# A fused FFN, windowed attention and FFN block: the second x tile loaded ahead of the weights, the values' stores and loads moved from SyncE's queue to ScalarE's

## The chip, the cores and the metric

The kernel runs on the 8 cores of one Trainium2 chip. Each core computes one of the 8 batch entries, with all weights on every core, and no core talks to another. The metric is the device time in microseconds of the slowest core; lower is better. The times of before are three runs of the same program.

## The reference

For each batch entry, x has 1024 tokens of 256 channels. Three residual steps follow each other, each on a layernorm of x without scale and shift:

```
x = x + 0.5 * ffn(layernorm(x))
x = x + attention(layernorm(x))
x = x + 0.5 * ffn(layernorm(x))

ffn(y):        y_prev = y shifted by one token
               r = sigmoid((mu_r*y + (1-mu_r)*y_prev) @ W_r.T)
               k = relu((mu_k*y + (1-mu_k)*y_prev) @ W_k.T) ** 2
               return r * (k @ W_v.T)

attention(y):  q, k, v = y @ qkv_w.T + qkv_b        (16 heads of 16 channels)
               for each offset o of 40 (0 to 32, 48, 64, 96, 128, 192, 256, 384):
                   logit[o] = (q . k[token - o]) / 4 * (1 + q . scale_embed[o]) + pos_bias[o]
               p = softmax over the 40 offsets (offsets before token 0 masked)
               out = sum over o of p[o] * v[token - o], times a gain per head
               return (out * sigmoid(y @ gate_w.T + gate_b)) @ out_w.T + out_b
```

All of it is in 32-bit floats.

## The kernel before, in words

The 1024 tokens are 8 tiles of 128. Every tile t goes through the first FFN (parts named f0_...), the attention, and the second FFN (f1_...). The work is cut into some 60 kinds of parts, each for 8 tiles, and each part belongs to one engine. A table, `PLACES`, gives each part of each tile a number; `order` (L157) sorts an engine's parts by these numbers, and each engine then runs its own list strictly in that order. Nothing is started by the numbers themselves: an engine goes on when the semaphores that a part waits for have come. So what decides is only the order on each engine.

The parts that matter here, by engine:

- SyncE (L310 on) issues DMAs. First the inputs: x of tile 0 (L314, `load_x(0)`), `first` (identity and the mixing factors, L317), the k and r weights of the FFN together (`w3[:, 0:2]`, L318, 512 KB), x of tile 1 (`load_x(1)`), the v weights (L320), x of tiles 2 and 3, x of tiles 4 to 7, the attention's weights, and zeros for the scratch areas in DRAM. Then, in the order of the table: `store_scores` (L371, scores to DRAM), `load_near` (L379, the same scores back in a skewed pattern, which makes diagonals to columns), `store_values` (L337, V of a tile to DRAM, L339), `load_moved` (L342, V shifted by 96, 64 and 48 tokens from DRAM into a ring of 4, L352 and L355), `load_windows` (L358, probabilities from DRAM into a window of keys) and `store_out` (L388).
- `load_moved(t)` waits for the store of the values t to have landed, for the loads of tile t-2, and for `fpv` of tile t-3, which frees the place in the ring. `far_values` (fpv, on GpSimd) waits for these loads.
- ScalarE normalizes (f0_norm, a_norm, L654 and L686), scales the transposed tile (`other`, L666), applies the FFN's activations (f0_act, f1_act: relu L675, tanh L677, square L680), copies q, k and the expanded keys kbd (L719), the gate, the scores to SBUF (`ssb`, L749), the far scores (`fsb`, `flg`), takes the exponent (L770), and stores the probabilities to DRAM on a queue of its own (`store_probabilities`, L772).
- VectorE computes the statistics (L408), mixes a tile with its shifted copy (f0_mix, L439), ends an FFN (f0_end, L448 and L451), and does the softmax (mult L486, bias L496, mx L502, sub L510, sum L517, rcp L523, p L528), the sum of the far values (ftok, L535, L537, L539), the gated output (L546) and the residual (x_att, L553).
- GpSimd computes the reciprocal deviation (f0_nrm, L572 and L574), the far products (prod, L597), the far values (fpv, L610), and fills some zeros (`zero`).
- PE: transposes (T, L798), the k and r products of an FFN (`ffn_kr`: L820 and L823), its v products (L834), q, k, v and gate (L840, L861), near scores (L883 to L889), q with the scale embedding (qs, L902), far scores (L914), their transpose (farT, L922), the attention's outputs (pv: L938, L944, L950), and the projection (out, L963). Products with zeros (`warm_up`, L974) keep PE at work at the start: nine first, and six behind the transposes of tiles 0 and 1.

Only one tile of `psX`, the place in PSUM for transposes, is in use at a time: a transpose waits until the tile before it was read by ScalarE and VectorE. `ffn_kr(0, 0)` waits for both weights together (`wkr_loaded`).

In the text a part is named with its tile: kr 0 is f0_kr of tile 0, pv 7 the outputs of tile 7. An FFN part without f0 or f1 is of the first FFN.

## Time and profile before

| | us |
|---|---|
| median of 3 runs | 188.53 |
| lowest and highest run | 187.25, 190.74 |
| profiled execution | 181.61 |
| its span on the slowest core (core 2) | 179.8 |
| spans of the 8 cores | 175.6 to 179.8 |

The profiled execution is one run of the same program with the profiler on; its span goes from the first to the last instruction of the slowest core. All rows below come from this execution. A row of a timeline has the start in us from the span's start, how long the merged instructions took from the first start to the last end, the engine, the source line, the operation, what is written and read, and how many instructions were merged; in brackets stands how long the engine had been idle and what released it. PE counts two matmul records for one 32-bit product. SPq and ACTq are the sequencers of SyncE and ScalarE issuing a DMA.

### The profile page before, as it was taken

What the parts mean: (1) busy time and instruction counts of PE and PEld (TensorE: products, weight loads), DVE (VectorE), ACT (ScalarE), POOL (GpSimd) and SP (SyncE); (2) the same over time, 40 slices, a digit from 0 to 9 for tenths busy, and PEclk for the clock granted to TensorE, in tenths of its full rate; (3) what the DMA queues carried; (4) which work ended last, traced back from release to release, by engine and by line L of the source; (5) the groups of instructions that cost most, each with busy time, mean ns of one, the idle gap of its engine ahead of it and who ended that gap; (6) DMA issues with size and microseconds to landing.
All of it is one profiled execution on the core that took longest, in us unless ns stands there. A gap on an engine that the chain in (4) does not pass through costs nothing.

```text
span 179.8 us, 4558 instructions; the slowest of 8 cores (175.6 to 179.8 us)
## 1 busy us (share of the span) xinstructions
PE 153.9 (86%) x1658; PEld 117.3 (65%) x1658; DVE 131.4 (73%) x294; ACT 100.1 (56%) x281; POOL 108.5 (60%) x116
## 2 busy tenths in 40 slices
PE   7849896999999768999598899999759499899992
PEld 7739774997878636667376658647427465669771
DVE  6074596833785798898799965999995599597443
ACT  2322967699764589438249346746571252164940
POOL 7142059598929939935999987599967003631100
PEclk9999999999999996999999999999988999999999
DMA  5998220002424947692976778647969557421011
GB/s 111 155 374 311 106 108 14 0 0 103 143 86 165 172 42 233 165 156 72 185 241 176 88 217 171 60 168 176 210 132 121 142 165 109 120 84 33 0 58 58
DMA packets 46237, 23.51 MB, mean 131 GB/s; under 512 B 35944, under 2 KB 41672, under 8 KB 46088
## 3 DMA queue, kind: packets, MB, share of 16 engines
q1 hardware_dynamic: 12296, 21.07, 40.5%
q10 hardware_dynamic: 33920, 2.16, 14.1%
q8 instruction: 13, 0.21, 0.5%
q14 instruction: 8, 0.07, 0.1%
HBM read 13.49 MB, written 9.73 MB: 129 GB/s over the span
## 4 chain that ended last, share of the span: by engine, by line
PE 50%; DMA 15%; DVE 14%; ACT 8%; issue 7%; SPq 2%; POOL 1%; ACTq 0%; DVEq 0%; POOLq 0%
DMA scores<-ssb 7%; PE psQ L840 6%; PE psK L834 5%; PE psK L820 5%; PE psV L944 5%; PE psK L823 4%; DMA lg<-scores 4%; DMA X<-x 4%; PE psV L861 3%; PE psF L914 3%; PE psV L840 3%; PE psX L798 3%; PE psS L902 2%; PE psQ L963 2%; PE psS L889 2%
## 5 line engine op out<-in xcount | busy, mean ns | idle before, releaser
L597 POOL TENSOR_TENSOR prod<-kT,qT 128x512 f32<-128x512 f32 (+1 forms) x24 | 37.8, 1605 | 11.6 <-ACT qT L702 4.7
L610 POOL TENSOR_TENSOR fpv<-Vm,ex 128x512 f32<-128x512 f32 x16 | 18.9, 1200 | 16.3 <-DVE ftok L539 16.3
L572 POOL TENSOR_TENSOR f_rstd<-f_mv,mhalf 128x1 f32<-128x1 f32 x16 | 11.1, 697 | 25.5 <-DVE f_mv L412 25.5
L666 ACT ACTIVATE other<-psX,nmu 128x128 f32<-128x128 f32 x64 | 18.3, 373 | 5.6 <-PE psX L798 5.5
L719 ACT ACTIVATE kbd<-kT,few_sb 128x256 f32<-128x256 f32 x32 | 18.7, 769 | 0.2
L820 PE MATMUL psK<-xk,w 128*128 128x128 f32 x128 | 18.1, 287 | 0.0
L654 ACT ACTIVATE f_xn<-X,f_shift,f_rstd 128x256 f32<-128x256 f32 x16 | 9.7, 605 | 14.9 <-POOL f_shift L574 14.9
L439 DVE SCALAR_TENSOR_TENSOR xk<-psX,first_sb,other 128x128 f32<-128x128 f32 x32 | 9.7, 344 | 11.0 <-ACT other L666 10.9
L944 PE MATMUL psV<-pk,vp 128*32 128x128 f32 x256 | 17.5, 399 | 0.0
L834 PE MATMUL psK<-w,ka 128*128 128x256 f32 x64 | 16.6, 384 | 1.0 <-ACT ka L680 1.0
L820 PEld LDWEIGHTS psK<-xk,w 128*128 128x128 f32 x128 | 16.6, 200 | 1.0 <-issue 0.7
L823 PE MATMUL psK<-w,xr 128*128 128x256 f32 x64 | 16.6, 382 | 0.0
L840 PE MATMUL psQ<-a_xT,w 128*128 128x128 f32 x128 | 16.0, 278 | 0.6 <-DVE X L553 0.6
L840 PEld LDWEIGHTS psQ<-a_xT,w 128*128 128x128 f32 x128 | 14.9, 192 | 1.5 <-issue 1.4
L610 POOL TENSOR_TENSOR fpv<-V,ex 128x768 f32<-128x768 f32 x8 | 13.7, 1715 | 0.0
L834 PEld LDWEIGHTS psK<-w,ka 128*128 128x128 f32 x64 | 11.4, 190 | 3.5 <-ACT th L677 2.1
L675 ACT ACTIVATE kr<-psK 128x256 f32<-128x256 f32 x16 | 6.4, 398 | 12.8 <-PE psK L823 12.8
L798 PE MATMUL psX<-first_sb,f_xn 128*128 128x128 f32 x32 | 6.9, 299 | 6.9 <-ACT f_xn L654 5.8
L749 ACT ACTIVATE ssb<-psS 128x512 f32<-128x512 f32 x16 | 8.7, 599 | 7.1 <-PE psS L889 7.0
L486 DVE SCALAR_TENSOR_TENSOR lg<-psS,lg 128x320 f32<-128x320 f32 x16 | 7.1, 484 | 6.8 <-DMA lg<-scores 5.4
L823 PEld LDWEIGHTS psK<-w,xr 128*128 128x128 f32 x64 | 11.2, 195 | 0.8
L770 ACT ACTIVATE ex<-ex 128x640 f32<-128x640 f32 x8 | 6.0, 746 | 10.2 <-DVE ex L510 10.2
(85 smaller groups left out, 364.0 us busy)
## 6 DMA issues: line engine op xcount, KB each, us to landing
scores<-ssb SPq DMA_DIRECT2D x8, 512.0 KB, 2.9
pk<-probabilities SPq DMA_DIRECT2D x24, 128.0 KB, 2.9
lg<-scores SPq DMA_DIRECT2D x32, 66.0 KB, 2.2
probabilities<-ex ACTq DMA_DIRECT2D x8, 264.0 KB, 6.2
Vm<-values SPq DMA_DIRECT2D x8, 256.0 KB, 3.0
w<-w_qkvg SPq DMA_DIRECT2D x1, 1024.0 KB, 10.7
probabilities<-pk SPq DMA_DIRECT2D x2, 512.0 KB
values<-V SPq DMA_DIRECT2D x8, 128.0 KB, 2.7
```

What stands on the lines that cost most here:

```text
L439: last = nc.vector.scalar_tensor_tensor(dst[:, f, t % 2, ch, :], psX[:, 0, ch * P:(ch + 1) * P], mu[:, ch:ch + 1], other[:, i, ch, t * P:( ...
L572: nc.gpsimd.tensor_tensor(rstd, mv[:, 1:2], mhalf[:, :], ALU.pow).then_inc(S[who + "_rstd"], 1)
L597: last = nc.gpsimd.tensor_tensor(prod[:, :, k:k + n, :], keys, qT[:, t % 2, :, :].unsqueeze(2) .to_broadcast([P, DC, n, P]), ALU.mult)
L610: last = nc.gpsimd.tensor_tensor(fpv[:, k:k + n, :].rearrange("p o (h d) -> p o h d", d=HD), src.rearrange("p o (h d) -> p o h d", d=HD), ...
L666: last = nc.scalar.activation(other[:, i, ch, 1 + t * P:1 + (t + 1) * P], psX[:, 0, ch * P:(ch + 1) * P], ACT.Copy, scale=nmu[:, i, ch:ch ...
L719: last = nc.scalar.activation(kbd[:, t % 2, :, :, h], kT[:, :, PAD + t * P:PAD + (t + 1) * P], ACT.Copy, scale=mask4[:, h:h + 1])
L798: last = nc.tensor.transpose(psX[:, 0, ch * P:(ch + 1) * P], x[:, ch * P:(ch + 1) * P], ident)
L820: nc.tensor.matmul(psK[:, t % 2, 0, e * P:(e + 1) * P], wk[:, ch, e * P:(e + 1) * P], xk[:, f, par, ch, :], start=(ch == 0), stop=(ch == D ...
L823: last = nc.tensor.matmul(psK[:, t % 2, 1, :], xr[:, f, par, ch, :], wr[:, ch, :], start=(ch == 0), stop=(ch == DC - 1))
L834: last = nc.tensor.matmul(psK[:, t % 2, 0, :], ka[:, f, t % 2, ch, :], wv[:, ch, :], start=(ch == 0), stop=(ch == DC - 1))
L840: last = nc.tensor.matmul(dst, w4[:, ch, col:col + P], a_xT[:, t % 2, ch, :], start=(ch == 0), stop=(ch == DC - 1))
L944: nc.tensor.matmul(psV[rows_out, ch, :], vp[:, t % 3, g, a, :], pk[:, t % 2, :, 2 * g + a], start=False, stop=False, skip_group_check=True)
```

## The change

Four things change:

- SyncE issues x of tile 1 before the FFN weights, and the k and the r weights as two DMAs of 256 KB with a semaphore each. PE waits for the k weights ahead of the k products and for the r weights ahead of the r products.
- `store_values` and `load_moved` are now issued by ScalarE, on its own queue, with the same waits.
- The warm-up products are 11 at the start (9 before), 7 behind the transpose of tile 0 (6) and 2 behind that of tile 1 (6).
- The whole table of places has new numbers, so the order on all engines is new.

```diff
@@ SyncE
             load_x(0)
             sp.dma_start(first[:, :], c["first"]).then_inc(S["first_loaded"], 16)
-            sp.dma_start(w3[:, 0:2, :, :], c["w_ffn"][:, 0:2, :, :]).then_inc(S["wkr_loaded"], 16)
             load_x(1)
+            sp.dma_start(w3[:, 0, :, :], c["w_ffn"][:, 0, :, :]).then_inc(S["wk_loaded"], 16)
+            sp.dma_start(w3[:, 1, :, :], c["w_ffn"][:, 1, :, :]).then_inc(S["wr_loaded"], 16)
             sp.dma_start(w3[:, 2, :, :], c["w_ffn"][:, 2, :, :]).then_inc(S["wv_loaded"], 16)
...
-            parts = {"vstore": store_values, "vload": load_moved, "pload": load_windows,
+            parts = {"pload": load_windows,
                      "sstore": store_scores, "near": load_near, "f1_store": store_out}
@@ ScalarE
+            def store_values(t):
+                act.wait_ge(S["v_ready"], t + 1)
+                nc.scalar.dma_start(v_dram[VPAD + t * P:VPAD + (t + 1) * P, :], V[:, PADT + t, :])\
+                    .then_inc(S[f"v_stored{t % 2}"], 16)
+
+            def load_moved(t):
+                par = t % 2
+                act.wait_ge(S[f"v_stored{par}"], by_parity(t))
+                if t == 0:
+                    act.wait_ge(S["dram_zeros"], 16 * 5)
+                wait(act, S[f"v_moved{par}"], MOVED_LOADS * (by_parity(t) - 16))
+                wait(act, S["fpv"], t - RING + 2)
...
-            parts = {"pstore": store_probabilities, "a_norm": att_norm, ...
+            parts = {"vstore": store_values, "vload": load_moved, "pstore": store_probabilities, "a_norm": att_norm, ...
@@ PE
-                    pe.wait_ge(S["wkr_loaded"], 16)
+                    pe.wait_ge(S["wk_loaded"], 16)
                 (the k products)
+                if t == 0:
+                    pe.wait_ge(S["wr_loaded"], 16)
                 (the r products)
...
-            warm_up(9)
+            warm_up(11)
...
                 if part == "f0_T" and t < 2:
-                    warm_up(6)
+                    warm_up(7 if t == 0 else 2)
```

What the new table makes of the orders, in the places that the text speaks of:

```
VectorE, start    before: stats0 stats1 mix0 stats2 stats3 stats4 mix1 mix2 end0
                  after:  stats0 stats1 mix0 mix1 stats2 stats3 end0 stats4 mix2
PE, start         before: T0 T1 kr0 T2 kr1 v0 T3 kr2 v1 v2 T4 kr3 a_T0 T5 qk0 vg0 v3 a_T1 kr4 T6 qk1
                  after:  T0 T1 kr0 kr1 v0 T2 T3 kr2 v1 T4 v2 kr3 a_T0 T5 qk0 v3 a_T1 vg0 T6 kr4 qk1
ScalarE, tile 1   before: q2 a_xT3 k2 gate1 ssb1 exp0 f0_act6 fsb1 pstore0
                  after:  q2 k2 vstore0 vstore1 gate1 vload0 ssb1 a_norm3 fsb1 f0_act6 exp0 flg1 a_xT3 a_norm4 vstore2 pstore0
PE, tile 1        before: scores1 far1 vg2 kr7 qs1 qk3 farT1
                  after:  far1 scores1 farT1 vg2 a_T3 qs1 qk3
ScalarE, tile 5   before: vp3 pstore3 gate5 ssb5
                  after:  vload3 vstore4 kbd5 a_xT6 a_norm7 pstore3 ssb5
PE, tile 7        before: vg6 f1_T0 qk7 scores6 far6 qs6 pv3 farT6 vg7 out3 f1_T1 scores7 f1_kr0 far7
                  after:  scores6 out2 f1_T0 qs5 vg6 qk7 far6 pv3 farT6 out3 f1_kr0 vg7 qs6 scores7 far7 f1_T1
ScalarE, tile 7   before: kbd7 pstore5 ssb7 f1_xT1 exp6 fsb7 f1_norm2 f1_act0 gate7 f1_xT2 pstore6
                  after:  kbd7 vp4 flg6 vload5 vp5 vstore6 f1_act0 pstore5 ssb7 fsb7 f1_norm2 f1_xT1 gate7 exp6 vload6
                          vstore7 f1_norm3 flg7 f1_xT2 vload7 pstore6
VectorE, tile 7   before: mult7 bias7 mx7 x_att4 sub7 f1_end0 sum7 rcp7 p7 at5 ftok6
                  after:  mult7 bias7 x_att4 mx7 f1_end0 sub7 ftok6 sum7 rcp7 p7 at5
PE behind pv7     both:   f1_T5 f1_v3 out7 f1_kr4 f1_T6 f1_kr5 f1_v4 f1_T7 f1_v5 f1_kr6 f1_kr7 f1_v6 f1_v7
```

## Rows read from the trace of the kernel before

**Rows 1.** Busy time by stretch, core 2 (PE, PEld, DVE, ACT, POOL, granted clock, DMA share, GB/s):

```profile
0.00:15.00 15.00, 10.46 (x46) 9.90 (x47) 7.21 (x28) 5.25 (x12) 6.84 (x16) 1.00 0.81 229
...
sum 179.80, PE 153.90 PEld 117.28 DVE 131.41 ACT 100.08 POOL 108.49; mean PE 12.82 PEld 9.77 DVE 10.95 ACT 8.34 POOL 9.04
```

**Rows 2.** The timeline of the start, core 2:

```profile
2.10 0.43 SPq L314 DMA_DIRECT2D X<-x  x1
...
3.39 0.43 DVE L408 BATCH_NORM_STATS2 f_st<-X 128x6 f32<-128x256 f32 x1 [0.24 <-DMA X<-x]
...
6.53 2.77 PE L974 MATMUL psF<-still 128*128 128x128 f32 x12
6.78 1.14 ACT L666 ACTIVATE other<-psX,nmu 128x128 f32<-128x128 f32 x4 [0.84 <-PE psX L798]
...
9.44 0.43 DVE L408 BATCH_NORM_STATS2 f_st<-X 128x6 f32<-128x256 f32 x1 [5.07 <-DMA X<-x]
...
11.97 0.69 PE L798 MATMUL psX<-first_sb,f_xn 128*128 128x128 f32 x2 [2.67 <-ACT f_xn L654]
...
15.01 1.92 PE L820 MATMUL psK<-xk,w 128*128 128x128 f32 x8
...
17.75 0.38 PE L798 MATMUL psX<-first_sb,f_xn 128*128 128x128 f32 x2
...
19.73 1.03 PE L834 MATMUL psK<-w,ka 128*128 128x256 f32 x4
...
30.13 1.95 PE L840 MATMUL psQ<-a_xT,w 128*128 128x128 f32 x16
```

**Rows 3.** Spans and mean granted clock of two cores:

```profile
core 1: 179.5 us, clock 0.981
...
core 4: 176.1 us, clock 0.990
```

**Rows 4.** PE's timeline, the first kr products on core 1, then on core 4:

```profile
15.73 1.69 PE L820 MATMUL psK<-xk,w 128*128 128x128 f32 x8
...
13.22 1.26 PE L820 MATMUL psK<-xk,w 128*128 128x128 f32 x8
```

**Rows 5.** Waits of SyncE's queue (us in total, times, longest us):

```profile
SPq L376 <- ACT ssb L749: 57.7, 8, 28.6
...
SPq L352 <- DMA values<-V: 3.9, 1, 3.9
```

**Rows 6.** The instructions on the values in DRAM (ns min/median/max of one issue):

```profile
L339 SPq DMA_DIRECT2D values<-V x8: 320/426/1156, 43.4 to 139.3; - x8
L352 SPq DMA_DIRECT2D Vm<-values x8: 382/386/453, 48.0 to 143.7; - x8
L355 SPq DMA_DIRECT2D Vm<-values x8: 467/507/829, 48.4 to 144.1; - x8
...
DMA to landing us min/median/max: 1.7/3.0/7.1
```

**Rows 7.** Timeline: store of probabilities, store of scores, their load; tiles 5, 7:

```profile
98.87 0.37 ACTq L779 DMA_DIRECT2D probabilities<-ex  x1
...
102.19 0.34 SPq L376 DMA_DIRECT2D scores<-ssb  x1
...
105.78 1.72 SPq L385 DMA_DIRECT2D lg<-scores  x4
...
124.80 0.40 ACTq L779 DMA_DIRECT2D probabilities<-ex  x1
...
127.21 0.33 SPq L376 DMA_DIRECT2D scores<-ssb  x1
...
134.35 2.59 SPq L385 DMA_DIRECT2D lg<-scores  x4
```

**Rows 8.** Timeline of VectorE and PE at the last tile:

```profile
150.47 0.42 DVE L539 TENSOR_TENSOR ftok<-fpv 128x256 f32<-128x256 f32 x1
...
158.64 0.27 PE L938 MATMUL psV<-first_sb,ftok 128*128 128x128 f32 x1
```

More of the change, by code:

```diff
@@ L110 @@
-    "scores": (36.321, 50.830, 65.133, 70.072, 86.140, 95.848, 109.732, 124.878),
-    "far": (36.944, 51.850, 60.988, 69.809, 88.907, 98.447, 110.087, 126.487),
-    "gate": (37.454, 52.961, 65.849, 70.282, 86.167, 97.940, 111.706, 131.116),
-    "ssb": (38.402, 53.225, 62.517, 75.736, 84.933, 100.771, 109.696, 124.128),
-    "fsb": (39.295, 54.966, 64.125, 71.688, 89.063, 102.501, 110.854, 126.524),
-    "farT": (39.364, 59.483, 65.907, 75.095, 91.628, 105.262, 119.887, 130.418),
-    "flg": (41.101, 58.859, 66.846, 79.537, 90.661, 102.885, 117.750, 134.165),
@@ L124 @@
-    "exp": (54.013, 63.884, 77.180, 90.636, 100.979, 114.723, 126.409, 135.605),
-    "sum": (55.221, 66.313, 77.696, 91.893, 101.264, 119.405, 127.391, 139.062),
-    "rcp": (55.603, 69.388, 80.578, 94.351, 101.379, 120.415, 127.534, 139.324),
-    "pstore": (56.148, 74.844, 82.697, 96.953, 107.682, 121.967, 131.812, 139.461),
-    "p": (57.423, 69.947, 83.549, 94.519, 103.502, 121.160, 130.848, 140.992),
-    "vp": (60.637, 80.984, 82.451, 95.506, 110.453, 116.643, 135.694, 138.840),
-    "ftok": (63.890, 77.367, 91.538, 108.604, 117.302, 131.440, 143.151, 152.870),
@@ new lines @@
+    "zero": (-0.844,),
[6 rows of a table added]
+    "a_nrm": (15.673, 16.795, 40.119, 51.381, 54.276, 67.613, 75.268, 89.327),
+    "a_stats": (16.579, 21.106, 26.175, 35.911, 51.277, 52.770, 70.366, 86.891),
+    "ob": (17.342, 43.078, 44.655, 53.616, 79.743, 129.493, 159.816, 163.859),
+    "a_norm": (20.870, 29.374, 38.925, 49.733, 55.696, 67.180, 76.447, 95.334),
+    "a_T": (23.033, 28.892, 40.913, 50.520, 57.046, 68.793, 78.223, 102.136),
+    "a_xT": (25.757, 30.622, 43.607, 53.923, 58.281, 72.813, 94.768, 105.690),
@@ new lines @@
+    "qk": (26.704, 33.612, 42.611, 56.659, 67.794, 85.583, 98.219, 112.241),
+    "prod": (26.937, 47.251, 51.600, 73.018, 76.424, 95.360, 110.597, 117.208),
[4 rows of a table added]
+    "kbd": (32.187, 44.958, 56.546, 65.365, 80.327, 93.334, 101.895, 115.443),
+    "vp": (32.462, 72.979, 82.360, 86.188, 115.796, 116.430, 138.539, 149.932),
+    "scores": (33.997, 48.513, 58.240, 69.901, 83.627, 96.652, 102.916, 123.195),
+    "sstore": (35.139, 52.173, 62.979, 75.979, 85.595, 104.300, 107.743, 124.784),
+    "ssb": (37.114, 48.478, 59.499, 73.363, 84.499, 96.023, 108.440, 121.008),
@@ new lines @@
+    "gate": (38.230, 47.721, 57.981, 73.122, 81.889, 97.364, 112.673, 125.619),
+    "far": (39.490, 47.069, 58.003, 76.019, 83.185, 96.985, 113.805, 124.558),
+    "qs": (40.604, 54.261, 65.405, 73.905, 85.253, 109.236, 122.329, 126.723),
+    "farT": (41.538, 49.364, 62.059, 78.689, 86.566, 98.276, 115.231, 131.822),
+    "fsb": (42.106, 49.860, 63.932, 79.878, 84.813, 96.969, 111.059, 122.329),
+    "flg": (42.865, 53.345, 64.471, 79.988, 91.919, 98.132, 116.416, 131.907),
+    "near": (43.429, 60.640, 64.327, 80.204, 92.256, 104.773, 111.587, 130.864),
@@ new lines @@
+    "exp": (50.521, 61.155, 73.395, 86.773, 99.129, 113.133, 126.148, 143.501),
+    "sum": (51.879, 64.900, 75.910, 91.508, 99.845, 118.033, 128.739, 143.257),
+    "rcp": (53.143, 67.970, 79.870, 94.232, 100.543, 118.329, 129.358, 144.544),
+    "p": (53.890, 68.764, 80.398, 94.418, 102.465, 120.325, 130.051, 145.214),
+    "pstore": (56.121, 72.471, 80.745, 95.575, 110.010, 120.923, 135.599, 145.233),
+    "ftok": (63.711, 75.324, 90.372, 111.471, 122.087, 130.808, 143.184, 151.315),
+    "fpv": (68.635, 73.581, 79.945, 98.748, 112.846, 122.253, 138.532, 151.120),
@@ L147 @@
+    "pload": (72.727, 77.737, 101.433, 106.832, 117.140, 140.933, 144.822, 154.327),
+    "pv": (76.320, 84.439, 101.503, 114.288, 126.800, 141.105, 145.067, 153.816),
+    "at": (78.308, 93.229, 104.236, 118.108, 135.749, 145.747, 150.443, 157.326),
+    "x_att": (81.822, 96.407, 105.138, 121.306, 140.824, 151.392, 155.728, 159.259),
+    "out": (82.627, 96.599, 104.652, 116.835, 134.835, 146.873, 152.889, 157.098),
[11 rows of a table added]
 }
```

61 lines of the change are left out of this document (15 added, 46 removed), and 49 rows, old and new, of the table PLACES.

## The prediction

> **What bounds the kernel now.** I read the engines' sums first, then the start instruction by instruction, then the same place on other cores, the queues' waits, and the last tile. PE is busy 153.90 of 179.80 us and ScalarE 100.08; PE is the nearest to a bound, but in the first 15 us it has only 10.46, much of it warm-up [rows 1]. What can be won lies in this start and in the gaps of later tiles.
>
> The start [rows 2]: statistics of tile 0 begin at 3.39. x of tile 1 is issued at 2.10, behind the 512 KB of k and r weights, and VectorE stands until 9.44 for it. From there to its transpose are 2.5 us (11.97); six warm-up products follow (2.77 for such six at 6.53), and only at 15.01 does the first product pass (kr 0) begin. Its own input could long be there: `other` of tile 0 ends at 7.92, but the mixing stands on VectorE behind the statistics of tile 1. The wait for tile 1 delays tile 0.
>
> Does this reach the end? The eight cores make the test: on core 4 the first kr pass starts at 13.22 and its span is 176.1; on core 1 it is 15.73 and 179.5 [rows 3, 4]. 2.5 us later at the start go with 3.4 us at the end. Two pairs prove no slope, but nothing between absorbs the delay.
>
> SyncE's queue: it stands 57.7 us for ScalarE's scores, eight times in eight [rows 5]. It is always there before the scores are; the values' stores and loads in its queue thus delay no store of scores. Their one stall, 3.9 us for a landing of values, stands late, ahead of the loads of tile 6's probabilities.
>
> **The change part by part.** *x of tile 1 third.* Its issue moves one slot up, to about 1.65, and 194 KB instead of 706 KB are ahead of it. Tile 0 was used 2.67 us after its issue (it is issued first, at 0.72, and used at 3.39 [rows 2]). The same gives 4.3; I bound it by 4.3 and the old 9.44 less 0.45 (nothing gained but the slot), and take 4.6, near tile 0's row, since nothing large lies ahead. ScalarE then normalises tile 1 behind `other` of tile 0, done by 8.6. PE: eleven warm-ups instead of nine (0.93 us more) reach tile 0's transpose without a gap; seven behind it cost 3.2 (at 2.77 for six) and end at 9.9; transpose 0.5, two more warm-ups 0.9, kr 0 at 11.3. The mixing of tile 0 is over by 9.2. So kr 0 comes 3.7 us earlier.
>
> This doesn't pass on whole. The new order does kr 0, kr 1 and v 0 before the transpose of tile 2; in the old one kr 1 and v 0 come behind it, up to 20.8 (19.73 and 1.03), 2.8 us [rows 2]. The transpose thus comes at 11.3 + 2.7 (kr 0, 15.01 to 17.75) + 2.8 = 16.8, against 17.75: 0.9 gained. From it to the attention's first projection (qk 0, 30.13) were 12.4 us; 2.8 of PE work are taken out of them, but PE also waits there for mixing and activations, which stay. Bounds: 0 and 2.8; I take 1.5, about half. Together 2.4.
>
> *TensorE's clock.* The granted clock shows 1.00 for 0 to 15 us [rows 1], but the durations say more: twelve warm-up records of 128 columns take 2.77 at 6.53, 0.23 each, and v 0's four of 256 columns take 1.03 at 19.73, 0.13 for 128. The first is the lower of the two levels (1.2 GHz), the second the upper (2.4 GHz). kr 0, eight in 1.92, lies between. Ahead of the rise PE stood still from 9.3 to 11.97. The new order has no such gap. If the rise comes by 7, the seven warm-ups are short, tile 1's transpose waits for the mixing (9.2), kr 0 starts near 10.0 and takes 2.0 instead of 2.7: 2.1 us more by qk 0, so 4.5. Bounds 2.4 and 4.5; I take the middle, 3.4.
>
> The Trainium skill (TensorE: Matmul & The Clock Gate, Part 1: The HAM clock gate) has the clock rise after sustained work, at a point that varies from run to run; by that rule 4.5 would come out on some cores and 2.4 on others. The trace agrees: on this core the warm-ups at 6.53 are still at the lower level after work from 1.04 on with one pause.
>
> *k and r weights apart.* One issue more (0.43) on SyncE at the start. Cover: the weights' two halves are used at 11.3 and 12.3, behind 450 and 706 KB; the 706 KB of before were in by 9.44 (tile 1 behind them had landed). 0; without that cover, up to 0.5.
>
> *Stores and loads to ScalarE.* SyncE loses 24 issues, ScalarE gains them: 8 x (0.43 + 0.39 + 0.51) = 10.6 us of issuing [rows 6]. ScalarE is busy 100.1 of 179.8 and idle mostly where it waits for PE or VectorE; its own store shows 0.40 [rows 7], so 0.40 x 24 = 9.6 is the other figure. What counts is where a wait is queued. Load 0 waits for store 0, two entries ahead (store 1 and gate 1, 0.4 + 0.5): landing 3.0 (1.7 to 7.1, [rows 6]) leaves 2.1 us in which the scores of tile 1, a_norm 3 and fsb 1 stand behind it, and PE's farT 1, which now comes directly after the scores, waits for fsb 1. Load 7 stands three entries behind store 7, ahead of the store of tile 6's probabilities. The waits for ring places (fpv, three tiles back) were over long before. Bounds of the part: 0 (ScalarE idles there anyway) and 2.1 + 10.6 = 12.7; below nothing, -3.9, if the one stall of SyncE was on the path. I take +0.6: the loads 1 to 6 have eight or more entries between store and load, so only load 0 can bind, and ScalarE's idle time is near.
>
> The Trainium skill (DMA: Bandwidth & Descriptors, Issuing engines are not separate DMA queues) says that queues of different engines run on the same 16 DMA engines and that splitting them saves only sequencer time. By that, this part can gain at most what SyncE's issuing costs on the path, which is nothing in seven tiles: the sum would be the same. Its trace side is the next part.
>
> *The order written anew.* All five engines' orders move. The place that I can price is the last tile. The end hangs on pv 7 (158.64 [rows 8]): what PE does behind it is the same list in both orders, 21.2 us to the span's end. pv 7 waits for a chain from the scores of tile 7. In the new order f1_kr 0 stands before these scores and one transpose (0.38) behind them; a kr pass takes 2.1 at the upper level (its products are sixteen times 128 columns, at the 0.13 of v 0): +1.7. In VectorE's order ftok 6 (about 2.1 us, an estimate from its last addition, 0.42 at 150.47 for 256 of 1536 elements [rows 8]) now stands between exponent and sum of tile 7, and f1_end 0 ahead of the subtraction: 0.85 for two operations of 0.42. The exponent covers part of it: +2.1 on the chain. Against this, the store of scores 7 took 7.1 us (127.21 to 134.35), issued 2.4 behind a store of probabilities; scores 5, issued 3.3 behind one, took 3.6 [rows 7]. In the new order f1_act 0 and then vg 7 and qs 6 lie between that store and scores 7, so the gap is about 4, an estimate, and the landing about 3.4: -3.7. Sum +0.1. Other tiles change their gaps both ways (tile 5's store now follows directly behind one: +3.5, tile 4's and 6's are clear): 0, with -3 and +3 as bounds from these same rows.
>
> *The slowest core.* The kernel is timed by it. The spread of x 1's arrival (2.5 us of start between cores 4 and 1, [rows 4]) goes; x 2 and 3 keep theirs. Core 2 is late by 1.8 of that (15.01 against 13.22), and the 3.7 above already holds most of it: bounds 0 and 1.5, I take 0.7.
>
> Sum: -3.4 + 0 + 0.6 + 0.1 + 0 - 0.7 = -3.4. The profiled execution took 181.6 (span 179.8) and goes to 178.2. The median of the runs shown is 188.53, 6.9 above; the sum doesn't depend on where that comes from, so I carry the difference: 188.5 - 3.4 = 185.1, 1.8% less. A measurement of this kernel can tell about 2% (3.8 us) from no change.
>
> **The rivals.**
> *A, more than the sum:* the clock rises before kr 0 (-4.5), the spread goes fully (-1.5), the last tile's store is clear and load 0 costs nothing: -6.0, 182.5. For it: the whole start is a chain of waits; cores 1 and 4 give more than one for one. Against: x 2 and 3 now land just before they are used.
> *B, the gain is given back:* the last tile's store of scores meets another transfer and stays at 7.1, so the -3.7 falls away and the longer chain (+1.7 + 2.1) stays: -3.4 + 3.7 = +0.3, 188.8. For it: transfers collide in this kernel as orders fall. Against: the larger gap.
> *C, slower:* ScalarE's in-order queue becomes the cycle's bound. Place: between k t and exp t of each tile. The three issues of a tile (0.43 + 0.39 + 0.51 = 1.33 us) come on the chain from scores to scores in the seven tiles from 43 to 127: 9.3 - 3.4 = +5.9, 194.4. It makes the kernel slower at all from 0.49 us a tile on (3.4 / 7), and by over 2% from 1.03. For it: scores wait behind these issues in tiles 1 and 5. Against: ScalarE is idle for 44%.
> *D, it does nothing:* tile 1 lands no earlier, since all loads share the engines: 0, 188.5. Against: tile 0's row.
>
> **Chances.** Forecast 0.42 (185.1, own range 183 to 187: 0.17 below the 2% line, 0.25 within); A 0.27, all faster; B and D together 0.17 (0.14 within, 0.03 slower); C 0.14 (0.11 slower, 0.03 within). So faster by over 2% 0.44, within 2% 0.42, slower 0.14. The range reaches down through most of A, 181, and up through B, 190; C's upper part is left out.
>
> **What would show it.** Right: statistics of tile 1 before 5.5, kr 0 between 10 and 11.5, qk 0 between 25.6 and 27.7; no stall of ScalarE at loads 1 to 6; scores' store 7 under 5 us; pv 7 some 3.4 earlier. Wrong: statistics of tile 1 still near 9; qk 0 as before; ScalarE idle ahead of a load more than once; the gap in the start's gain closing tile by tile from 60 us on.

## The result and the profile after

The change took 187.38 us (median of 20 runs, 184.58 to 191.96), the kernel before 185.94 beside it (20 runs, 181.40 to 196.63). The ratio is 1.0147, 95% interval 1.0076 to 1.0219: 1.5% slower, where 1.8% faster was forecast. The ratios in this document compare fast runs alone, those in which neither half of the chip was longer at a lower clock (e1 below has none, so its ratio is weak evidence). The medians of all runs differ by 0.8%. The profiled execution took 188.9.

The spans and granted clocks of its cores (two of the eight):

```profile
core 2: 187.1 us, clock 0.897
...
core 5: 178.3 us, clock 0.990
```

Core 5 has the clock that core 4 of before had (0.990, 176.1 us [rows 3]). These two are compared below: at the same clock the change is 2.2 us longer. More runs say the same: of the change's 20 runs and the 74 runs of before that were taken beside the experiments below, the cores with a clock of 0.985 or more have spans of 177.9 (4 cores) and 176.0 us (35). So the order of the work costs about 2 us by itself. Over all cores of these runs the mean span is 182.5 against 180.4 and the mean clock 0.940 against 0.957. What the lower clock adds isn't separated: among cores at 0.93 to 0.95 the change's are no longer than before's (182.4 for 19 cores, 183.8 for 74).

Up to kr 0 the start came as forecast (timeline, core 5, answering to [rows 2]):

```profile
1.63 0.42 SPq L314 DMA_DIRECT2D X<-x  x1
...
4.64 0.43 DVE L388 BATCH_NORM_STATS2 f_st<-X 128x6 f32<-128x256 f32 x1 [0.38 <-DMA X<-x]
...
6.13 1.73 PE L977 MATMUL psF<-still 128*128 128x128 f32 x14
...
9.48 1.06 PE L821 MATMUL psK<-xk,w 128*128 128x128 f32 x8
...
17.35 0.41 PE L799 MATMUL psX<-first_sb,f_xn 128*128 128x128 f32 x2 [2.65 <-DVE xr L419]
...
25.31 1.95 PE L843 MATMUL psQ<-a_xT,w 128*128 128x128 f32 x16
```

Statistics of tile 1 begin at 4.64 (forecast 4.6), the seven warm-up products are already at the upper level (14 records in 1.73, 0.12 each; the same on all eight cores), and kr 0 starts at 9.48, on the other cores at up to 11.1. Then the transpose of tile 2 waits 2.65 us for the mixing of tile 1, again on all cores. qk 0 comes at 25.31; over the eight cores it is 2.0 earlier (28.9 to 26.9). The table follows the tiles, in us from the span's start, each read from the timelines of SyncE, VectorE, ScalarE and PE:

| | before, core 4 | after, core 5 | difference |
|---|---|---|---|
| qk 0 | 27.56 | 25.31 | -2.25 |
| store of scores 0 | 40.45 | 36.25 | -4.2 |
| store of scores 1 | 51.58 | 50.23 | -1.35 |
| store of scores 2 | 63.81 | 60.98 | -2.8 |
| store of scores 3 | 73.90 | 73.95 | 0.0 |
| near load 6 | 115.95 | 114.22 | -1.7 |
| mult 6 | 120.05 | 124.89 | +4.8 |
| store of probabilities 6 | 130.65 | 137.49 | +6.8 |
| store of scores 7 | 124.97 | 128.33 | +3.4 |
| mult 7 | 137.61 | 137.75 | +0.1 |
| store of probabilities 7 | 144.90 | 146.88 | +2.0 |
| pv 7 | 155.00 | 157.27 | +2.3 |

The lead is gone by tile 3, and only part of it in stalls. Ahead of qk 0 both orders have the same work on PE, so 2.25 is what the start gained on these cores. The 4.2 at scores 0 holds 1.95 more, which is no gain: before runs kr 5 and T 7 ahead of scores 0, the change behind them. The stretch from the first product of scores 0 to that of scores 3, in three windows each, core 4 of before and core 5 of the change (sums; the first number is the length in us):

```profile
sum 33.48, PE 29.03 PEld 21.88 DVE 25.33 ACT 24.38 POOL 26.29; mean PE 9.68 PEld 7.29 DVE 8.44 ACT 8.13 POOL 8.76
sum 37.72, PE 31.73 PEld 25.08 DVE 27.87 ACT 24.16 POOL 29.76; mean PE 10.58 PEld 8.36 DVE 9.29 ACT 8.05 POOL 9.92
```

The stretch is 4.2 us longer. PE works 2.7 more in it (kr 5, T 7 and qk 4 more, far 3 less) and stands 1.5 more (6.0 against 4.45). From scores 0 to scores 1 alone it takes 13.98 instead of 11.04 us, and PE is busy throughout in both. So of the 2.25 gained at qk 0, some 0.75 went into work that the new order runs ahead of scores 3, and 1.5 into waits.

Two of these stalls, PE's timeline of core 5:

```profile
51.02 0.44 PE L925 MATMUL psF<-first_sb,fsb 128*128 128x128 f32 x2 [1.94 <-ACT fsb L736]
...
58.54 0.31 PE L886 MATMUL psS<-kbd,qT 64*32 64x128 f32 x2 [1.17 <-ACT kbd L699]
```

The larger loss is in tile 6 (PE's timeline, core 5):

```profile
115.61 0.30 PE L941 MATMUL psV<-first_sb,ftok 128*128 128x128 f32 x1 [2.15 <-ACT gate L708]
...
119.46 1.13 PE L966 MATMUL psQ<-wo,at 128*128 128x256 f32 x4 [0.16 <-DVE at L526]
120.42 1.05 PE L821 MATMUL psK<-xk,w 128*128 128x128 f32 x8
...
123.05 1.05 PE L843 MATMUL psV<-a_xT,w 128*128 128x128 f32 x8
124.03 0.81 PE L905 MATMUL psS<-few_sb,qT 64*128 64x160 f32 x8
125.92 0.31 PE L886 MATMUL psS<-kbd,qT 64*32 64x128 f32 x2 [1.08 <-DVE lg L466]
```

The near load of tile 6 is issued at 114.22. But qs 6, the other input of mult 6, stands in the new order behind pv 3, farT 6, out 3, f1_kr 0 and vg 7, and so behind a stall of 2.15 us; in before it ran ahead of pv 3 (PE, core 4 of before):

```profile
113.33 0.81 PE L902 MATMUL psS<-few_sb,qT 64*128 64x160 f32 x8 [0.27 <-ACT ssb L749]
```

Scores 7 wait for mult 6 in turn. VectorE and the stores there (two timelines of core 5):

```profile
124.89 0.89 DVE L466 SCALAR_TENSOR_TENSOR lg<-psS,lg 128x320 f32<-128x320 f32 x2 [0.35 <-PE psS L905]
```

```profile
108.02 0.38 ACTq L759 DMA_DIRECT2D probabilities<-ex  x1
...
108.23 0.36 SPq L356 DMA_DIRECT2D scores<-ssb  x1
...
114.22 1.70 SPq L365 DMA_DIRECT2D lg<-scores  x4
...
122.86 0.38 ACTq L759 DMA_DIRECT2D probabilities<-ex  x1
...
128.33 0.34 SPq L356 DMA_DIRECT2D scores<-ssb  x1
131.28 1.73 SPq L365 DMA_DIRECT2D lg<-scores  x4
...
136.18 0.38 ACTq L777 DMA_DIRECT2D Vm<-values  x1
136.58 0.81 ACTq L780 DMA_DIRECT2D Vm<-values  x1
137.49 0.40 ACTq L759 DMA_DIRECT2D probabilities<-ex  x1
```

These answer to [rows 7]. Scores 7 land clear of other stores, in 2.95 us (6.7 on core 4 of before). Scores 6 are stored 0.2 us behind a store of probabilities and take 6.0. And load 7 of the values holds ScalarE's queue until 136.18, with the probabilities of tile 6 behind it.

Both places lie on the chain that ended last on this core (followed back from the last instruction through what released each step; start and us):

```profile
124.10 0.77 PE psS L905 x8
...
124.89 0.04 DVE lg L466
...
132.13 4.03 DMA values<-V
136.18 0.38 ACTq L777
...
137.49 5.76 DMA probabilities<-ex
...
144.99 2.45 DMA pk_before<-probabilities
...
147.64 0.30 PE psV L941
...
157.27 0.30 PE psV L941
```

It runs from qs 6 over the softmax of tile 6 to the store of the values 7, for whose landing load 7 waits; then to the store of probabilities 6, their loads, pv 6 (147.64) and, with PE hardly idle, pv 7 (157.27). Scores 7 and the softmax of tile 7 aren't on it. On all eight cores the chain passes qs 6. The landing of the probabilities of tile 6 is on it on four (cores 2 to 5); on the others it goes on over PE, ScalarE and VectorE, on core 0 over the softmax of tile 7. On core 4 of before it goes through the stores of scores 6 and 7 and the softmax of tile 7.

### The profile page after: what moved, and what is told of

Its sections match the earlier page's. It is cut to its first block, busy times and chain, and to the rows that moved or that the text cites. A ratio compares the mean times of both kernels' runs of the same rounds, so it can differ in the third digit from the quotient of the medians.

```text
span 187.1 us, 4555 instructions; the slowest of 8 cores (178.3 to 187.1 us)
## 1 busy us (share of the span) xinstructions
PE 160.5 (86%) x1656; PEld 122.7 (66%) x1656; DVE 135.4 (72%) x294; ACT 100.6 (54%) x281; POOL 106.8 (57%) x116
## 4 chain that ended last, share of the span: by engine, by line
PE 61%; DMA 12%; ACT 8%; DVE 8%; issue 5%; SPq 2%; ACTq 1%; POOL 0%; DVEq 0%; POOLq 0%
PE psK L837 8%; PE psQ L843 8%; PE psK L821 7%; PE psK L826 7%; PE psV L947 4%; DMA probabilities<-ex 4%; PE psV L864 4%; PE psV L843 4%; PE psQ L966 4%; PE psF L917 3%; DMA X<-x 3%; PE psX L799 3%; DMA scores<-ssb 2%; PE psS L892 2%; PE psS L905 2%
## 5 line engine op out<-in xcount | busy, mean ns | idle before, releaser
L577 POOL TENSOR_TENSOR prod<-kT,qT 128x512 f32<-128x512 f32 (+1 forms) x24 | 36.5, 1549 | 13.4 <-ACT kT L687 6.2
L590 POOL TENSOR_TENSOR fpv<-Vm,ex 128x512 f32<-128x512 f32 x16 | 17.7, 1126 | 23.2 <-DVE ftok L519 12.5
L552 POOL TENSOR_TENSOR f_rstd<-f_mv,mhalf 128x1 f32<-128x1 f32 x16 | 9.9, 619 | 20.1 <-DVE f_mv L392 20.1
L837 PE MATMUL psK<-w,ka 128*128 128x256 f32 x64 | 19.4, 432 | 1.9 <-ACT ka L660 1.8
L826 PE MATMUL psK<-w,xr 128*128 128x256 f32 x64 | 18.7, 421 | 0.0
L843 PEld LDWEIGHTS psQ<-a_xT,w 128*128 128x128 f32 x128 | 16.5, 207 | 1.1 <-issue 0.8
L843 PE MATMUL psQ<-a_xT,w 128*128 128x128 f32 x128 | 17.2, 292 | 0.0
L837 PEld LDWEIGHTS psK<-w,ka 128*128 128x128 f32 x64 | 13.0, 216 | 4.7 <-ACT th L657 2.6
L428 DVE SCALAR_TENSOR_TENSOR rv<-th,psK 128x256 f32<-128x256 f32 x16 | 6.7, 416 | 7.7 <-PE psK L837 7.6
L497 DVE TENSOR_REDUCE sm<-ex 128x16 f32<-128x640 f32 x8 | 9.9, 1237 | 2.7 <-ACT ex L750 2.7
```

The source lines that it names most:

```text
L497: nc.vector.tensor_reduce(sm[:, :], ex[:, t % 2, :, :].rearrange("p o h -> p h o"), AX.X, ALU.add)\
L552: nc.gpsimd.tensor_tensor(rstd, mv[:, 1:2], mhalf[:, :], ALU.pow).then_inc(S[who + "_rstd"], 1)
L577: last = nc.gpsimd.tensor_tensor(prod[:, :, k:k + n, :], keys, qT[:, t % 2, :, :].unsqueeze(2) .to_broadcast([P, DC, n, P]), ALU.mult)
L590: last = nc.gpsimd.tensor_tensor(fpv[:, k:k + n, :].rearrange("p o (h d) -> p o h d", d=HD), src.rearrange("p o (h d) -> p o h d", d=HD), ...
L826: last = nc.tensor.matmul(psK[:, t % 2, 1, :], xr[:, f, par, ch, :], wr[:, ch, :], start=(ch == 0), stop=(ch == DC - 1))
L837: last = nc.tensor.matmul(psK[:, t % 2, 0, :], ka[:, f, t % 2, ch, :], wv[:, ch, :], start=(ch == 0), stop=(ch == DC - 1))
```

## The experiments

Each ratio is to the kernel before on the same chip. Milestones are means over the 8 cores of each profiled execution, with whatever clock these had. All kernels compute the whole reference. The ratios are of the slowest core and rest on few runs each. So the table gives beside them the mean of all cores' spans over all runs (us) and the mean granted clock, each with those of before on the same chip; for the change itself, before is the 74 runs named above.

| | mean span | before | mean clock | before |
|---|---|---|---|---|
| change | 182.5 | 180.4 | 0.940 | 0.957 |
| e1 | 182.7 | 180.7 | 0.947 | 0.956 |
| e2 | 183.5 | 180.7 | 0.956 | 0.956 |
| e3 | 191.7 | 180.7 | 0.924 | 0.956 |
| e4 | 189.6 | 180.7 | 0.918 | 0.956 |
| e5 | 181.7 | 179.8 | 0.950 | 0.966 |
| e6 | 183.4 | 179.8 | 0.962 | 0.966 |
| e7 | 180.5 | 179.8 | 0.966 | 0.966 |
| e8 | 181.3 | 179.8 | 0.963 | 0.966 |
| e9 | 181.0 | 180.5 | 0.951 | 0.953 |
| e10 | 182.0 | 180.5 | 0.953 | 0.953 |
| e11 | 183.5 | 180.5 | 0.946 | 0.953 |
| e12 | 182.4 | 180.5 | 0.948 | 0.953 |
| e13 | 180.7 | 179.9 | 0.963 | 0.963 |
| e14 | 180.3 | 179.9 | 0.961 | 0.963 |
| e15 | 188.4 | 179.9 | 0.935 | 0.963 |
| e16 | 184.7 | 179.9 | 0.949 | 0.963 |
| e17 | 182.8 | 181.1 | 0.930 | 0.946 |
| e18 | 182.3 | 181.1 | 0.930 | 0.946 |

**Parts of the change alone.**

Loads (e1): before, with the new load order, the two weight semaphores and the new warm-ups.

```diff
+            load_x(1)
+            sp.dma_start(w3[:, 0, :, :], ...).then_inc(S["wk_loaded"], 16)
+            sp.dma_start(w3[:, 1, :, :], ...).then_inc(S["wr_loaded"], 16)
-            warm_up(9) ... warm_up(6)
+            warm_up(11) ... warm_up(7 if t == 0 else 2)
```

> Before, with only the load order, the two weight semaphores and the warm-up counts (11, 7, 2) of the change; table of places and queues as before. Order theory (the new table loses in the middle and at the last tile what the start gains): statistics of tile 1 near 4.6, first kr products near 11, and 2 to 4 us less than before, ratio 0.98 to 0.99. ScalarE theory (issuing the values there costs the time): the same, 0.98 to 0.99. Clock theory (work packed more densely lowers the granted clock and gives the gain back): ratio near 1.00 with a mean granted clock 0.02 or more under before.

Measured 1.0357 (1.0233 to 1.0481), by the mean span only 1.1%; either way a loss, which none of the three theories had. qk 0 comes later, 30.4 instead of 28.9. kr 0 is early, but the old order then goes on with the transpose of tile 2, which waits for the mixing of tile 1 (PE, core 4):

```profile
10.50 1.06 PE L821 MATMUL psK<-xk,w 128*128 128x128 f32 x8
...
15.56 0.66 PE L799 MATMUL psX<-first_sb,f_xn 128*128 128x128 f32 x2 [3.13 <-DVE xr L440]
16.01 1.91 PE L821 MATMUL psK<-xk,w 128*128 128x128 f32 x8
```

Behind the gap of 3.13 us kr 1 takes 1.91 where kr 0 took 1.06: the clock has fallen back (granted 0.83 for 10 to 20 us, on the other cores 0.75 to 0.84; 1.00 on the same core of before).

Values (e2): before, with their stores and loads issued by ScalarE (`parts` as in the change, old table but for these two).

> Before, with only the values' stores and shifted loads issued by ScalarE, at the places that the change gives them; loads, warm-ups and all other places as before. Order theory: ratio 1.00, within 0.99 to 1.01. ScalarE theory: 1.02 to 1.03, ScalarE idle ahead of loads, the period between stores of scores longer than 12.0 us. Clock theory: 1.00.

1.0359 (1.0269 to 1.0448), at the same mean clock as before (0.956): the ScalarE theory's sign, with more than its 1.02 to 1.03 (1.6% by mean spans). On ScalarE's timeline of core 5 one load's issue takes 2.73 us and one 1.09, and what stands behind waits.

Order: before with the new table (e3); and the change with the values back on SyncE (e4).

> Before, with only the new table of places; values still issued by SyncE at the new places, old loads and warm-ups. Order theory: 1.02 to 1.04, the most of all, since the loss stands without the start's gain; first kr products near 13 to 15 and the store of scores 7 at 129 or later. ScalarE theory: 0.99 to 1.01. Clock theory: near 1.00 to 1.01 with the clock as before.

> The change with the values' stores and loads put back on SyncE, at the places of the new table. Order theory: as the whole change, 1.01 to 1.02. ScalarE theory: 0.98, the start's gain without ScalarE's cost. Clock theory: 1.01, clock as low as after the change.

1.0663 (1.0529 to 1.0797) for the table, the order theory's sign and more than its 1.02 to 1.04. The second took 196.76 against 187.24 beside it (medians). With the values on SyncE under this table the near load of tile 1 waits behind a store of values: from the store of scores 1 to it are 5.2 us, against 3.1 in the change. So the parts don't add. The values on ScalarE are worth about 4% in the new table (e4 against the change: 1.051 and 1.008 by medians, 1.049 and 1.012 by mean spans), while the old table loses by them. The new loads and warm-ups, a loss alone, gain 2.1 us of mean span in the new table (e3 191.7, e4 189.6).

The start's order too (e5): before, new loads, and the places of the first tiles' parts up to qk 0 from the new table.

> Before, with the new loads and warm-ups and, for the first FFN's parts ahead of qk 0 only, the new places (mix 1 ahead of the statistics of tile 2, kr 1 and v 0 ahead of T 2, and so on); the rest of the order and the queues as before. Order theory (the start's gain passes to the end if the middle keeps the old order): qk 0 two us or more earlier than before, store of scores 7 and the end earlier by the same 2 to 4 us, ratio 0.98 to 0.99. Clock theory (a start gained is given back by a lower granted clock later): qk 0 earlier by the same, but ratio 1.00 or more and mean clock of the cores under 0.95.

1.0330 (1.0247 to 1.0413). qk 0 is 1.2 earlier, and the store of scores 0 0.3 later than before. This isn't the order: between the two PE has the same list in both and no idle time. It is the clock, and the clock theory is the nearest here (mean 0.950 for 0.966). PE stands 2.65 us ahead of the transpose of tile 2 and 2.2 ahead of qk 0 (0.9 to 1.2 in the change), and qk 0 takes 2.9 to 3.5 us on all eight cores, for 1.95 on all cores of before and of the change. On core 3 it starts at 26.46 and takes 3.34, with a granted clock of 0.55 in that time.

So whether the old order would carry a lead on, e5 can't say; e11 and e13 below can.

**The last tiles.**

```diff
 e6: scores 7                 123.195 -> 120.0    (ahead of f1_kr 0)
 e7: ftok 6                   143.184 -> 146.0    (behind p 7)
     f1_end 0                 141.836 -> 142.9    (behind sub 7)
     store of probabilities 6 135.599 -> 133.3    (ahead of load 7)
 e8: e6 and ftok 6, f1_end 0 of e7, store of probabilities 4 110.010 -> 112.8
```

> The change, with one place altered: the near scores of tile 7 on PE ahead of f1_kr 0, vg 7 and qs 6 instead of behind them. Order theory (the last tile's chain starts late since these 5 us of PE work and the scaling of tile 6 lie ahead of scores 7): store of scores 7 3 to 5 us earlier, pv 7 and the end 2 to 4 us earlier than after the change, ratio to before 0.99 to 1.00. Queue theory (transfers of scores and probabilities collide wherever they are put): the store moves, but pv 7 doesn't, ratio 1.01 to 1.02.

> The change, with three places altered: on VectorE ftok 6 behind p 7 and f1_end 0 behind sub 7, as before; on ScalarE the store of tile 6's probabilities ahead of the shifted load 7 instead of behind it. Order theory: from the load of scores 7 to the store of its probabilities 2 us less (15.5 to about 13.3), the store of tile 6's probabilities 2 to 3 us earlier, the end 1 to 2 us earlier, ratio to before about 1.00 to 1.01. Queue theory: no change to the end, 1.015.

e6: 1.0394 (1.0257 to 1.0530). Scores 7 are stored 2.5 earlier, but the store takes 6.1 us instead of 3.6, so their near load goes out when it did (134.5 for 134.4), as the queue theory has it. And qs 6 now stands behind scores 7 on PE: mult 6 comes 2.0 later, pv 7 1.3. e7: 1.0226 (1.0145 to 1.0308), not told apart from the change by the time; in the trace the probabilities of tiles 6 and 7 are stored 1.8 and 1.2 earlier, pv 7 1.5, the order theory's direction, and the mean span is 0.4% over before's, for 1.2% in the change. e8, which joins them:

> The change, with both of these and the store of tile 4's probabilities moved from directly behind ssb 6 to behind gate 6, away from the store of scores 6. Order theory: the store of scores 6 lands in about 3 us instead of 6.5, the end 4 to 6 us earlier than after the change, ratio to before 0.98 to 0.99. Queue theory: 1.01.

1.0182 (1.0070 to 1.0294). The store of scores 6 lands in 4.1 us instead of 6.4, but pv 7 is where the change has it (160.95, 160.90), since mult 6 comes 2.4 later, as in e6.

**A control, and the loads again.**

> Nothing is changed in the kernel before: a control of the comparison itself, since each of the eight kernels so far was slower than before by 1.5 to 6.6%. If the comparison is even, the ratio is 1.00 (0.99 to 1.01) and mean clock and mean core span are those of the runs of before beside it. If a kernel in this place of the comparison is slower by itself, the ratio is 1.01 to 1.04, and the loss of the change (1.5%) says nothing.

The unchanged kernel (e9) took 188.55 (median of 8) beside 185.38 (median of 17), though its fastest run was 183.16 beside 182.59. So a median of eight runs can be 1.7% off by itself. Its mean span is 181.0 beside 180.5, 0.2% off. The change's 1.5% stands on its interval, on the spans at equal clock and on the traces.

> The kernel before with the new order of loads (x of tile 1 ahead, k and r weights apart), the warm-up products left at 9, 6 and 6. Theory Z (warm-ups): the loss of 3.6% of loads and warm-ups together comes from the four fewer products behind the transpose of tile 1, which leave PE idle and bring the clock down: ratio 1.00, mean clock as before, qk 0 at 28 or earlier. Theory G (gap): it comes from the earlier first pass itself, which leaves PE idle 3 us ahead of the transpose of tile 2 whatever the warm-ups are; six products instead of two put kr 0 later by 0.5 to 0.9 and shrink the gap by as much: ratio 1.03, mean clock 0.01 to 0.02 under that of before, qk 0 at 29 to 31.

This kernel (e10): 1.0084 (1.0007 to 1.0160), qk 0 at 29.1. It isn't decided. The ratio is near Z's and its interval doesn't meet that of e1, on another chip; by mean spans the two kernels lose much the same (0.8% and 1.1%). The mean clock is that of before, as Z has it; qk 0 lies where G has it, and on five of the eight cores the clock of 10 to 20 us is still 0.76 to 0.85.

Then fourteen more products with zeros in the gap behind kr 0 (e11):

```diff
+                if part == "f0_kr" and t == 0:
+                    warm_up(14)
```

> The kernel before with the new loads and warm-ups 11, 7 and 2 (as in the loads-only kernel, which took 1.036 of before), and fourteen more products with zeros behind kr 0, in the 3.1 us in which PE waits for the transpose of tile 2. Theory G (the clock falls back in this gap): kr 1 takes 1.0 to 1.2 instead of 1.9, the granted clock of 10 to 20 us is back at 0.95 or more, qk 0 comes 1.5 to 2.5 earlier than in the loads-only kernel (at 27.5 to 28.5), ratio 0.99 to 1.01. Theory W (too much work too early: whatever lifts PE's activity at the start is paid for with a lower clock later): the mean clock over the run stays 0.01 to 0.02 under that of before, ratio 1.03 or more, though qk 0 is early.

189.60 beside 185.38 (medians, no interval; the control had 188.55 there). PE, core 4:

```profile
11.98 3.29 PE L977 MATMUL psF<-still 128*128 128x128 f32 x28
15.16 0.41 PE L799 MATMUL psX<-first_sb,f_xn 128*128 128x128 f32 x2
15.40 1.06 PE L821 MATMUL psK<-xk,w 128*128 128x128 f32 x8
```

Theory G holds for its place: kr 1 takes 1.06, the granted clock from 10 to 50 us is 1.00 on all eight cores, qk 0 is 2.0 earlier than with the gap. Here the old order does carry the start's lead on, as far as scores 2: 0.5 us at qk 0 and at the stores of scores 0, 1 and 2 (in e13 0.8 at all four). It is lost at scores 3 (0.3 late; 0.1 early in e13). But theory G doesn't hold for the time: scores 4 come 5 us late. From the timelines of ScalarE, SyncE and VectorE on core 7:

```profile
83.20 0.38 ACTq L780 DMA_DIRECT2D probabilities<-ex  x1
...
83.31 2.51 SPq L386 DMA_DIRECT2D lg<-scores  x4
...
91.27 0.89 DVE L487 SCALAR_TENSOR_TENSOR lg<-psS,lg 128x320 f32<-128x320 f32 x2 [8.43 <-DMA lg<-scores]
```

The near load and the store of tile 2's probabilities go out within 0.1 us, and VectorE has the scores 8.0 us later. e13 shifts this one store:

```diff
 store_probabilities
+                if t == 2:
+                    act.wait_ge(S["near1"], NSUB * by_parity(3))
```

> The gap-filled kernel (before, new loads, fourteen warm-up products behind kr 0) with one wait more: the store of tile 2's probabilities waits until the near load of tile 3 has landed. Theory T (transfers collide: near load 3 takes 7.0 us there against 3.7 in before, because the store is issued within 0.4 us of it): near load 3 lands in 3.7 to 4.5 us, the scores of tile 4 are stored 2 to 3 us earlier than without the wait (93.2 on the mean of the cores, so 90.2 to 91.2), pv 7 likewise 2 to 3 earlier (162.7). Theory S (the load is slow for another reason, the clock or the load's own pattern): near load 3 still takes 6 us or more, scores 4 at 93, ratio as without the wait.

The same timelines of e13, core 7:

```profile
80.80 1.80 SPq L386 DMA_DIRECT2D lg<-scores  x4
...
85.05 0.37 ACTq L782 DMA_DIRECT2D probabilities<-ex  x1
...
85.07 0.91 DVE L487 SCALAR_TENSOR_TENSOR lg<-psS,lg 128x320 f32<-128x320 f32 x2 [3.45 <-DMA lg<-scores]
```

The load lands in 4.3 us here and in 3.9 on the mean (7.0 without the wait), scores 4 come 3.7 earlier, pv 7 2.3; 1.0035 (0.9969 to 1.0100), and by mean spans 0.4% over before where e11 has 1.6%. Theory T holds. Part is given back two steps on: the store of scores 4 now takes 5.8 instead of 3.4.

> The kernel before with one store of probabilities moved: that of tile 5, issued 1.7 us ahead of the store of scores 7 in before, goes behind f1_xT 2 on ScalarE and waits until the near load of tile 7 has landed. Theory T (transfers collide): the store of scores 7 lands in 3.0 to 4.0 us instead of 6.9, its near load in 3.8 to 4.5 instead of 6.0, so mult 7 comes 4.5 to 5 us earlier (139.2 to about 134.5); pv 7 gains 2 to 5 of it (156.8), since the probabilities of tiles 5 and 6 are then loaded 2 to 6 us later; ratio 0.975 to 0.99. Theory S (the transfers of the last tile are slow for another reason): the store still takes 6 us or more; ratio 1.00 to 1.03, later by the probabilities of tile 5.

In before, with the store of tile 5's probabilities behind the landing of near load 7 (e16): 1.0288 (1.0188 to 1.0387). The store of scores 7 took 4.7 instead of 6.9 and the near load landed within 3.8, the time to the store that waits for it; so far theory T. But mult 7 came 3.7 later, not 5 earlier. The held store holds ScalarE's whole list: on core 6 two stores of probabilities go out together from 135.76 on (two issues in 3.29 us), and `flg` 7, another input of mult 7, only at 139.66. The windows of tile 5 were loaded at 141.57, and pv 5 came 9.5 later. The collision was cheaper than its cure.

**Where the start's gain goes in the change.** e12 is e7 with farT 1 behind vg 2 and load 0 behind fsb 1, e14 is e7 with one number more, e15 moves scores 7 as well, e17 mult 6 and ftok 4:

```diff
 e14: qs 6      122.329 -> 114.0    (ahead of pv 3)
 e15: scores 7  123.195 -> 118.0    (ahead of f1_kr 0)
 e17: mult 6    122.340 -> 121.0, ftok 4 122.087 -> 127.6   (with e14)
```

> The change with the mended last tile (ftok 6 behind p 7, f1_end 0 behind sub 7, the store of tile 6's probabilities ahead of load 7: 1.023 to 1.8% slower before, 1.2 us less to p 7), and in tile 1 farT 1 behind vg 2 on PE and load 0 behind fsb 1 on ScalarE. Theory E (the start's 4 us are lost in tile 1, where PE stands 1.94 us for farT 1 and 1.17 ahead of scores 2): the stall of 1.94 goes, scores 2 to 4 are stored 1.5 to 3 us earlier than in the change, ratio 0.985 to 1.00. Theory F (the loss is spread, each stall has another behind it): the stall of farT goes, the next product waits instead, stores of scores 2 on within 0.7 of the change's, ratio 1.01 to 1.02.

The stall at farT 1 went (0.2 us is left), and scores 2 were stored at 62.5 instead of 62.7, and at 61.9 in e7, from which this kernel differs in these two places alone: theory F. Medians 189.65 beside 185.38 (control 188.55). The count above fits: of the 4.2 us that PE takes longer from scores 0 to scores 3, 2.7 are work and not waiting.

> The change with the mended last tile, and qs 6 ahead of pv 3 on PE, where before has it, and nothing else moved. Theory Q (the loss sits in tile 6: mult 6 waits for qs 6 behind 2.15 us of stall for pv 3, a kr pass and vg 7): from the near load of tile 6 to mult 6 takes 4 to 6 us instead of 10.2, the store of tile 6's probabilities comes 3 to 5 us earlier (137.8 to about 134), pv 7 1.5 to 4 earlier (159.4), ratio 0.98 to 1.00. Theory R (tile 6 isn't on the path: the end hangs on the scores of tile 7 behind f1_kr 0): probabilities 6 earlier, scores 7 at 130 to 131 and pv 7 within 0.7 of 159.4, ratio 1.01 to 1.02.

1.0013 (0.9941 to 1.0085), as before; by mean spans 0.2% over it. Against the change the probabilities of tile 6 are stored 3.3 earlier and pv 7 comes 2.7 earlier (160.9 to 158.2). Against e7, from which the move of qs 6 alone sets it apart, mult 6 comes 1.4 earlier, the probabilities 1.5, pv 7 1.2. Theory Q has the sign, each step smaller than it said: from near load 6 to mult 6 are still 8.3 us, for 4 to 6.

> e14 with scores 7 ahead of f1_kr 0 and vg 7 as well. If Q and R are both part of it (two chains to the end): scores 7 stored at 126 to 128 instead of 130.9, pv 7 1 to 3 us ahead of e14's, ratio 0.97 to 0.99. If moving scores 7 only brings it next to the store of tile 5's probabilities (as in e6, where the store of scores 7 took 6.1 us instead of 3.6): scores 7 stored 2 to 3 us earlier, but its near load within 1 us of e14's, ratio as e14.

1.0441 (1.0323 to 1.0560). Neither expectation. ScalarE's timeline of e15 (core 2):

```profile
130.51 0.38 ACT L655 ACTIVATE kr<-psK 128x256 f32<-128x256 f32 x1 [8.85 <-PE psK L826]
...
130.99 0.38 ACTq L759 DMA_DIRECT2D probabilities<-ex  x1
...
131.75 1.09 ACT L729 ACTIVATE ssb<-psS 128x512 f32<-128x512 f32 x2 [0.27 <-issue]
```

f1_act 0 stands on ScalarE ahead of the store of probabilities 5 and of ssb 7. With f1_kr 0 behind scores 7 on PE, all three wait for it: the probabilities of tile 5 are stored 7.6 later than in e14, scores 7 4.5.

> e14 with mult 6 ahead of x_att 3 and ftok 4 on VectorE, and ftok 4 behind sub 6. Theory V (VectorE's order holds the rest of the loss in tile 6): mult 6 comes 2 to 3.5 us earlier, probabilities 6 go from 136.3 to 133.5 to 135, scores 7 are stored at 126.5 to 128 instead of 129.5. But they are then 1.5 to 3 us behind the store of tile 5's probabilities (124.5), and a store of scores so near behind one lands in 5.5 to 6.5 instead of 3.9, so near load 7 comes only 0 to 1.5 earlier; pv 7 1 to 2.5 earlier (158.2), ratio 0.985 to 1.00. Theory M (mult 6 was bound by the landing of its load all along): mult 6 within 1 us of e14's, ratio 1.00.

1.0162 (1.0048 to 1.0276). VectorE's timeline (core 2):

```profile
119.89 0.88 DVE L466 SCALAR_TENSOR_TENSOR lg<-psS,lg 128x320 f32<-128x320 f32 x2
...
123.59 0.42 DVE L449 TENSOR_TENSOR V<-psV,few_sb 128x256 f32<-128x256 f32 x1 [1.63 <-PE psV L843]
123.94 0.81 DVE L476 TENSOR_TENSOR lg<-lg,late_sb 128x640 f32<-128x640 f32 x1
```

Mult 6 is earlier by 2.0 relative to its near load, as theory V has it, but V 7 stands between it and bias 6, and waits for vg 7 on PE: another wait took the old one's place. Theory V's gain at pv 7 didn't come. e18 is e17 with the store of probabilities 4 behind gate 6:

> e17 with the store of tile 4's probabilities behind gate 6 on ScalarE (about 116.5 instead of 109.5), so that it no longer goes 1.1 us ahead of the store of scores 6. Theory T (transfers collide): scores 6 land in 3.5 to 4.5 us instead of 7.1, near load 6 starts 2.5 to 3.5 earlier (117.7 to about 114.7). If mult 6 was bound by this load in e17, another 1 to 2 us earlier, ratio 0.97 to 0.99; if by VectorE, no more than 0.5 and ratio as e17, or up to 0.01 over it, since the probabilities of tile 4 are loaded 3 us later.

It took 1.0159 (1.0078 to 1.0241); scores 6 landed in 4.2 instead of 6.5. On the cores of both kernels with a mean clock over 0.9 near load 6 starts 2.6 earlier, and mult 6 comes only 0.3 earlier: it was bound by VectorE's list.

## Why the prediction was wrong

- *x of tile 1, kr 0, clock.* Right up to kr 0: 4.64 for 4.6; kr 0 9.5 to 11.1 for 10 to 11.3; the clock up ahead of it. But for a clock that rises by 7 the working gave 4.5 at qk 0. It rose so early on all eight cores, and qk 0 gained 2.0 on the mean and 2.25 between cores 4 and 5, under the lower bound of 2.4: the transpose of tile 2 waits 2.65 us for a mixing that the working didn't price. The term of -3.4 was too large here already.
- *The step that failed:* "nothing between absorbs the delay", from two pairs of cores of before [rows 3, 4]. Within one order a lead does pass on, as these cores and e11 and e13 up to scores 2 show. But the change has another order, and in it the 2.25 us of qk 0 are gone by scores 3: 0.75 in work that now runs ahead of scores 3, 1.5 in more waiting of PE. Which waits of tiles 1 to 3 would have to go to keep it isn't settled; taking one away (e12) changed nothing.
- *The path to the end.* I priced tile 7, took the end to hang on it, and let "other tiles" stand at 0. Tile 7 was nearly exact at equal clock: from mult 7 to the store of probabilities 7 are 9.13 us for 7.29 (+1.8, forecast +2.1), the landing of scores 7 shrank by 3.75 (forecast 3.7). But the chain that ended last goes through qs 6 on all eight cores, and on four of them on through the probabilities of tile 6. qs 6 behind pv 3, f1_kr 0 and vg 7 wasn't read from the order's list, where it stood: mult 6 +4.8, the store of probabilities 6 +6.8. e7 and qs 6 together (e14) took 2.7 us of pv 7 back. I also called the store of scores 6 clear; it went out 0.2 behind another and took 6.0.
- *f1_kr 0 ahead of scores 7, +1.7.* Not shown as a cost of its own. Scores 7 moved ahead of it are stored 2.5 earlier but land no earlier (e6), and in e15 f1_act 0, which f1_kr 0 feeds, holds back what scores 7 need.
- *Values on ScalarE, +0.6.* No one number: +3.6% on the old order, a gain of about 4% in the new. Load 0 (e12) wasn't the place; load 7 was named and priced at nothing, and held the probabilities of tile 6, which are on the chain to the end on four cores.
- *The slowest core, -0.7.* Not seen: the spread of kr 0 over the cores fell from 3.2 to 1.6 us, but that of qk 0 stayed at 2.9. The mean clock was lower (0.940 for 0.957). Whether the change causes that is open: e7 and e14, with the same start and nearly the same table, have the clock of before beside them (0.966 for 0.966, 0.961 for 0.963), e17 and e18 a lower one (0.930 for 0.946).
- *The rivals.* B is the nearest, a gain given back, but in tiles 1 to 3 and 6, not by scores 7. C has the sign, not the place: no issue per tile adds up to its 5.9. D is excluded by the start, A by the sum.
